# Two-layer convolution block on 8 cores: other orders of squares and logarithms, low halves on other engines, erf in pairs, an earlier w_c, 12 unread matmuls

## Chip, cores and metric

One Trainium2 chip, all 8 cores. Each core computes two of the sixteen images with the same program. The metric is the device time of the slowest core, in microseconds (us).

## What is computed

For `x` of shape (16, 56, 56, 384), with 32 groups of 12 channels:

```
n   = group_norm(x)
x_h = shift_rows(n) @ w_h + b_h           # channel c comes from the row SHIFTS[c % 8] above, -2 to 2
x_c = n @ w_c + b_c
a   = mean over the image of (2 x_h + x_c)
a   = gelu(a @ w_r1 + b_r1) @ w_r2 + b_r2 # exact gelu (erf); softmax over 3 gives gates per channel
x1  = x + (x_h*(a0 + a1) + x_c*a2) @ w_p + b_p
m   = group_norm(x1)
s   = sum of m over 5 columns
out = x1 + sum over 20 channels of s*s / (sum over 20 channels and 5 columns of m*m, times a border count)
```

## The kernel before, in words

**Data.** An image is 7 chunks of 8 rows (448 pixels); channels lie on the partitions in three tiles of 128. Numbers that feed a float16 product are split in a high half (rounded) and a low half (the rest), and a product is high·high + low·high + high·low.

**First layer by folding.** The gates depend on means of x alone. So each image is read once for its statistics, and `w_h` and `w_c`, scaled by the gates, are multiplied with `w_p` into one set of weights, the fold (6 parts of 9 matmuls of 384 columns, L1407 to L1422). Three parts take the gated `w_h`, three the gated `w_c`. ScalarE writes the high half of each part (L866), VectorE adds a diagonal to the last three in PSUM (L1173) and writes all low halves (L1179). Then x1 is 21 projections for each image (7 chunks by 3 channel tiles, 16 matmuls each, L1450), which ScalarE writes with the residual (`keep`, L897). For the first chunk VectorE first takes the mean from two extra columns (L1189 to L1195). Shifted copies of x (`sh`) are made by 16 DMAs for each chunk, 10 on SP's queue, 6 on GpSimd's (L606).

**Second layer.** For each chunk ScalarE squares (`z`, `stat`, L917), VectorE makes sliding sums by scans (`window` L1251, `energy` L1260), ScalarE squares the sums (`ssq`, L923), DMAs copy rows at the borders of the channel tiles (`edges`, L654), ScalarE scales them (`escale`, L934), VectorE makes their low halves (`edge`, L1277), TensorE sums over 20 channels (L1343, L1349; `dens` and `nums` in the last round), ScalarE takes the reciprocal by a logarithm and an exponential (`logs`, L949 and L952), and VectorE multiplies (L1292).

**What sets the order.** Five strings of words, written out by hand (L538 to L573), run through `rounds(do)`: every engine walks the same list and does its own part of each word, so a word's place sets the order on each engine's queue, SP's and GpSimd's among them. `ROUND_READ` reads image 0 and finds its gates, `ROUND_FOLD` is its fold, `ROUND_FIRST` projects it while the second layer starts on it and image 1 is read (`read:0` to `read:6`), `ROUND_BOTH` is the fold of image 1 and its projections beside the second layer of image 0, `ROUND_LAST` is the second layer of image 1.

**The start.** SP issues the loads in order: x of 7 chunks (in the order `READS` = 6 5 4 0 1 2 3) with w_h and w_r1 after the fourth, then two blobs of constants, w_c, biases, w_r2, w_p, and w_h once more. In `read:c`, VectorE takes statistics (L1009) and ScalarE writes the high half of x (L884). The low half is a subtraction: by GpSimd for reads 0, 1, 2, 4, 5, 6 (`BY_POOL`, L764), by VectorE for the others and for all of image 1 (L1017). `moments0` (L996 to L999, L984, L985) makes the moments, `norm0` sums them over groups on TensorE (L1307) and gives the normalisation; for image 0 TensorE then also does `branch(1, wc)` (L1316) and a product of biases (L1367). `hidden` is the product before gelu (L1384) and on VectorE the erf as a quotient of two polynomials (L1084, six steps of which each waits for the one before). After `pads0` ScalarE writes the high halves of w_r2 and w_p and scales both in place, and GpSimd subtracts for their low halves (L771). `gate` is the last product (L1394), the softmax, a column `u` of the biases, then the gated weights: ScalarE high halves (L849, L857) and gated w_c (L852), VectorE the rest (L1144, L1150, L1154). `bias` multiplies `u` with w_p (L1404). `place` moves means to the shifted order (L1325).

## Time and profile before

| | us |
|---|---|
| median of 3 runs (315.1 to 316.53) | 315.98 |
| the profiled execution | 316.31 |
| its span, first to last instruction of its slowest core (core 1) | 314.2 |
| spans of the 8 cores | 308.6 to 314.2 |
| busy in that span: TensorE / VectorE / ScalarE / GpSimd | 253.0 / 224.2 / 184.2 / 90.9 |

The profiled execution is 2.1 us longer than its span and 0.3 us above the median. PE is TensorE's matmuls, PEld its weight loads, DVE VectorE, ACT ScalarE, POOL GpSimd, SP the queue of SyncE. In a view in order of time, each line gives start, duration, engine, line, operation, what is written from what, and the count; brackets give the idle time of the engine before it and what ended it.

### The profile page before, as it was taken

How to read it: one execution, taken by the hardware profiler on the slowest of the kernel's cores; microseconds unless marked ns; L12 is line 12 of the kernel's file. 1: busy time of each engine (PE TensorE's matmuls, PEld its weight loads, DVE VectorE, ACT ScalarE, POOL GpSimd, SP SyncE). 2: the span in 40 equal slices, each digit the busy share in tenths (PEclk: the TensorE clock that was granted, in tenths of full speed). 3: DMA queues.
4: the chain of work that ended last, by engine and by line, in shares of the span. 5: the costliest groups of instructions: out<-in, count | busy, mean ns of one | idle time of the engine just before them, and what ended most of it. 6: DMA issues, size and time to landing. Idle time of an engine off the chain costs nothing.

```text
span 314.2 us, 4064 instructions; the slowest of 8 cores (308.6 to 314.2 us)
## 1 busy us (share of the span) xinstructions
PE 253.0 (81%) x1244; PEld 132.2 (42%) x1244; DVE 224.2 (71%) x448; ACT 184.2 (59%) x324; POOL 90.9 (29%) x139
## 2 busy tenths in 40 slices
PE   0051806998999599995699999999999998999970
PEld 0041803644454245553245554545555553534430
DVE  0878598468999964783796799959676567953334
ACT  2532526427666635477546978976767687745560
POOL 3839293004330011640203441311040402224210
PEclk9999999999999969999979999999999999999997
DMA  7998621047747704434911644675446814675765
GB/s 171 301 321 216 202 79 51 0 177 209 229 149 212 217 8 149 139 90 142 290 37 43 115 157 88 192 166 172 82 95 175 189 32 72 122 140 109 123 100 151
DMA packets 29746, 44.87 MB, mean 143 GB/s; under 512 B 7258, under 2 KB 25912, under 8 KB 29725
## 3 DMA queue, kind: packets, MB, share of 16 engines
...
q8 instruction: 10, 0.16, 0.2%
q14 instruction: 11, 0.09, 0.1%
...
## 4 chain that ended last, share of the span: by engine, by line
PE 38%; issue 19%; DVE 14%; DMA 12%; SPq 6%; ACT 6%; POOL 4%; ACTq 0%; POOLq 0%; DVEq 0%
PE ps_md L1450 20%; DMA stg<-in_xP 5%; PE ps_md L1343 4%; PE ps_nums L1343 4%; SPq L606 4%; DMA xin<-in_xP 4%; PE ps_nums L1419 3%; DVE ef L1084 2%; DMA edge<-arena 2%; POOL edge L654 2%; SPq L660 1%; PE ps_nums L1316 1%; PE ps_nums L1349 1%; PE ps_md L1349 1%; ACT x L897 1%
## 5 line engine op out<-in xcount | busy, mean ns | idle before, releaser
L1450 PE MATMUL ps_md<-hl,w 128*128 128x448 f16 (+1 forms) x378 | 80.2, 357 | 2.5 <-DVE w L1179 2.5
L606 POOL DMA_DIRECT2D sh<-hl x84 | 40.5, 491 | 99.5 <-PE ps_md L1450 88.9
L1450 PE MATMUL ps_md<-sh,w 128*128 128x448 f16 (+3 forms) x294 | 64.2, 358 | 4.8 <-ACT x L897 4.6
L1450 PEld LDWEIGHTS ps_md<-hl,w 128*128 128x128 f16 x378 | 37.2, 99 | 38.8 <-DVE w L1179 2.9
L897 ACT ACTIVATE x<-ps_md,yb 128x448 f32<-128x448 f32 x42 | 26.4, 628 | 41.2 <-PE ps_md L1450 25.8
L1450 PEld LDWEIGHTS ps_md<-sh,w 128*128 128x128 f16 (+1 forms) x294 | 28.3, 99 | 37.2 <-ACT x L897 7.1
L1251 DVE TENSOR_TENSOR_SCAN held<-x 128x464 f32<-128x464 f32 x30 | 31.5, 1105 | 0.0
L1343 PE MATMUL ps_md<-held,arena 128*128 128x448 f32 x60 | 26.7, 553 | 2.1 <-ACT arena L940 1.0
L1343 PE MATMUL ps_nums<-held,arena 128*128 128x448 f32 x60 | 26.8, 556 | 0.4 <-DVE held L1292 0.3
L1260 DVE TENSOR_TENSOR_SCAN held<-xq 128x464 f32<-128x464 f32 x21 | 22.0, 1103 | 2.4 <-DMA out_xP<-held 2.3
...
L923 ACT ACTIVATE held<-held,nb 128x464 f32<-128x464 f32 x30 | 18.2, 670 | 5.7 <-DVE held L1251 5.7
L1009 DVE BATCH_NORM_STATS2 st<-xin 128x6 f32<-128x448 f32 x27 | 15.1, 614 | 8.6 <-DMA xin<-in_xP 8.6
L934 ACT ACTIVATE edge<-edge,rs 38x928 f32<-38x928 f32 x10 | 10.7, 1067 | 15.3 <-DMA edge<-arena 6.6
L1316 PE MATMUL ps_nums<-held 128*128 128x96 f32 x18 | 4.2, 427 | 18.9 <-DMA held<-in_w_r 18.9
L917 ACT ACTIVATE xq<-x,nb 128x464 f32<-128x464 f32 x27 | 17.7, 671 | 0.0
L1277 DVE TENSOR_TENSOR edge<-edge 64x928 bf16<-64x928 f32 x10 | 11.9, 1195 | 7.6 <-ACT edge L934 7.4
L917 ACT ACTIVATE xin<-x,nb 128x464 f32<-128x464 f32 x24 | 16.1, 673 | 1.1 <-ACT xin L917 1.0
L1343 PEld LDWEIGHTS ps_nums<-held,arena 128*128 128x128 f32 x60 | 11.4, 194 | 10.5 <-issue 9.4
L1419 PE MATMUL ps_nums<-arena,xin 128*128 128x384 f16 (+1 forms) x72 | 14.3, 360 | 1.2 <-DVE xin L1144 0.9
L1343 PEld LDWEIGHTS ps_md<-held,arena 128*128 128x128 f32 x60 | 11.0, 189 | 9.2 <-issue 7.7
L1284 DVE SCALAR_TENSOR_TENSOR held<-ps_nums,held 128x448 f32<-128x448 f32 x15 | 9.2, 616 | 5.9 <-ACT held L943 5.9
...
## 6 DMA issues: line engine op xcount, KB each, us to landing
...
```

The source lines that it names most:

```text
L606: eng.dma_start(sh[row:row + EACH, SLOT[c], parts, 2:2 + CPX], hl[place:P:SHIFT_PERIOD, tiles, src_parts, a:a + CPX]).then_inc(ready[SLOT[ ...
L897: nc.scalar.activation(x1_rows(n, CHUNKS * i + c), pixels(ps_m[m % 2][:, a:a + CPX]), ACT.Identity, bias=yb[:, n:n + 1], scale=1.0 / WS).t ...
L917: nc.scalar.activation(to, x1[:, c % RING, n, LEAD:ROW], ACT.Square, bias=nb1[:, img, n:n + 1], scale=1.0, **total).then_inc(ready, 1)
L923: ins = nc.scalar.activation(sums(c)[:, kt, :], sums(c)[:, kt, :], ACT.Square, bias=nb5[:, c // CHUNKS, kt:kt + 1], scale=1.0)
L934: nc.scalar.activation(e, e, ACT.Copy, scale=rs2[0:EDGE_N, c // CHUNKS, KT:KT + 1]).then_inc(s_es, 1)
L1009: ins = nc.vector.bn_stats(st0[:, kt, d, :], src[:, kt, :])
L1251: nc.vector.tensor_tensor_scan(sums(c)[:, kt, :], x1[:, c % RING, kt, LEAD:ROW], x1[:, c % RING, kt, 0:SLAB], 0.0, ALU.add, ALU.subtract). ...
L1260: nc.vector.tensor_tensor_scan(energies(c)[:, kt, :], squares(c)[:, kt, LEAD:ROW], squares(c)[:, kt, 0:SLAB], 0.0, ALU.add, ALU.subtract). ...
L1277: nc.vector.tensor_tensor(high(down), up, high(up), ALU.subtract).then_inc(s_el, 1)
L1343: nc.tensor.matmul(bank(done, n, q), bands[done // CHUNKS][:, n, :], windows(slots[done % CHUNKS][:, q, n, :]), start=True, stop=False)
L1419: last = nc.tensor.matmul(fold_ps[c % len(fold_ps)][0:rows_n, 0:C], left[:, t, lp, kt * P:kt * P + rows_n], wp16[:, t, rp, :], start=(e == ...
L1450: last = nc.tensor.matmul(ps_m[m % 2][:, 0:CPX + e], w16[0:k_rows, f, wpart, n * P:(n + 1) * P], rhs, start=(t == 0), stop=(t == len(terms ...
```

## The change

1. **Loads.** w_c is loaded ahead of the last three chunks of x; the blob of zeros and ones comes in two loads, the second (its part that is not needed for the group sums of x) behind w_p.
2. **Setup.** TensorE does `branch(1, wc)` right behind `branch(0, wh_in)`, and ScalarE copies both after the last read.
3. **Low halves.** w_r2's and w_p's low halves are made by VectorE in one instruction each (scale and subtract), w_r2's behind `norm0`, w_p's in `gate`; ScalarE's two scalings in place are gone. For x, read 5's low half is VectorE's, in `gate` behind the gated weights; read 6's stays GpSimd's and waits for all six gated halves (`low`). The shifts of chunks 0, 1 and 2 of image 0 follow: chunk 0 first, chunk 1 behind read 5's half, chunk 2 behind read 6's.
4. **erf in pairs.** The polynomials are evaluated in three levels (t, t², t⁴) with five instructions, two of them beside another.
5. **u** is computed behind the gated weights; `bias` stands between fold:4 and fold:5 (for image 0 in `ROUND_FOLD`, for image 1 as `bias@0` in `ROUND_BOTH`); `place` on VectorE (`placed`) stands behind fold:0 for image 0.
6. **12 matmuls** (128x384, bf16) into an unread bank stand on TensorE's queue between the last product of `gate` and fold:0 (`warm`). Each fold part takes its three high·high terms first, then low·high, then high·low; only the last need w_p's low half.
7. **Words moved.** `read:0` and `read:1` of image 1 one keep later; `read:6` and `moments0` behind `keep:4.1`; `norm0` behind `project:5.1`; `gate` behind `project:6.1`; squares `stat:5.1` to `stat:6.2` around it, two of them now between fold parts; `vsum`, `vprod`, `rs2`, `escale` and `edge` of the second fold later.
8. **Last round.** ScalarE's order for each chunk is logarithm, `escale` of the next chunk, exponential (before: `escale`, logarithm, exponential). The first `dens` takes its banks in the order in which they come free.

```diff
         ROUND_READ = ("read:0 read:1 read:2 read:3 read:4 read:5 read:6 moments0 lost norm0 split:0 pads0 hidden place:0 "
-                      "shift0 gate bias",)
-        ROUND_FOLD = ("fold:0 fold:1 cols fold:2 fold:3 fold:4 fold:5",)
+                      "shift0 gate warm low",)
+        ROUND_FOLD = ("fold:0 placed:0 fold:1 cols fold:2 fold:3 fold:4 bias@-1 fold:5",)
         ROUND_FIRST = (
-            "project:0.0 keep:0.0 read:0 project:0.1 keep:0.1 read:1 project:0.2 keep:0.2 apart1 project:1.0 mean1 "
+            "project:0.0 keep:0.0 shift2 project:0.1 keep:0.1 read:0 project:0.2 keep:0.2 apart1 read:1 project:1.0 mean1 "
...
-            "read:6 z:3.0 window:3 project:4.0 z:3.1 keep:4.0 z:3.2 moments0 lost project:4.1 keep:4.1 project:4.2 "
+            "z:3.0 window:3 project:4.0 z:3.1 keep:4.0 z:3.2 project:4.1 keep:4.1 read:6 moments0 lost project:4.2 "
             "keep:4.2 ssq:3 store:4",
-            "project:5.0 keep:5.0 norm0 split:1 project:5.1 stat:4.0 stat:4.1 stat:4.2 keep:5.1 place:1 project:5.2 hidden "
+            "project:5.0 keep:5.0 project:5.1 norm0 split:1 stat:4.0 stat:4.1 stat:4.2 keep:5.1 project:5.2 place:1 hidden placed:1 "
             "keep:5.2 store:5 edges:0 energy:3",
-            "pads0 project:6.0 stat:5.0 keep:6.0 gate shift0 shift:2 project:6.1 keep:6.1 stat:5.1 stat:5.2 "
-            "project:6.2 stat:6.0 stat:6.1 keep:6.2 bias store:6 edges:1",
+            "pads0 project:6.0 stat:5.0 keep:6.0 stat:5.1 project:6.1 gate shift0 shift:2 stat:5.2 keep:6.1 "
+            "stat:6.0 project:6.2 keep:6.2 store:6 edges:1",
         ROUND_BOTH = (
-            "staged cols fold:0 stat:6.2 fold:1 fold:2 vsum:0 fold:3 fold:4 vprod:0 rs2:0 escale:0 fold:5 z:4.0 z:4.1 z:4.2 "
-            "edge:0 clear window:4 project:0.0 keep:0.0 energy:4 escale:1 tile:0.0 project:0.1 keep:0.1 edge:1 ssq:4 "
-            "z:5.0 tile:0.1 z:5.1 z:5.2 window:5 project:0.2 keep:0.2 apart1 tile:0.2 ssq:5 edges:2",
+            "staged cols fold:0 fold:1 fold:2 stat:6.1 fold:3 stat:6.2 fold:4 vsum:0 bias@0 fold:5 z:4.0 z:4.1 z:4.2 clear window:4 "
+            "project:0.0 vprod:0 keep:0.0 rs2:0 escale:0 edge:0 escale:1 project:0.1 keep:0.1 energy:4 "
+            "tile:0.0 edge:1 ssq:4 project:0.2 keep:0.2 apart1 z:5.0 tile:0.1 z:5.1 z:5.2 window:5 tile:0.2 ssq:5 edges:2",
         ROUND_LAST = (
-        ) + tuple(f"edges:{d + 2} escale:{d + 1} dens:{d} logs:{d} nums:{d} edge:{d + 1} ratio:{d} " +
+        ) + tuple(f"edges:{d + 2} dens:{d} logs:{d} escale:{d + 1} exps:{d} nums:{d} edge:{d + 1} ratio:{d} " +
...
-        BY_POOL = (0, 1, 2, 4, 5, 6)
+        BY_POOL = (0, 1, 2, 4, 6)
+        LATER = (5, 6)
...
             load_w(wr1, w_r1, s_w)
+            load_w(wc[:, :, :], wcT, s_wc)
             for c in range(4, CHUNKS):
                 load_x(c)
...
+                if what == "low":
+                    pool.wait_ge(s_gl, NF)
+                    low_by_pool(LATER[1])
...
+                        nc.vector.scalar_tensor_tensor(wr16[:, 1, :], wr2, WS, wr16[:, 0, :], ALU.mult,
+                                                       ALU.subtract).then_inc(s_wlo, 1)
...
-                    for t in range(1, len(ERF_TOP)):
-                        nc.vector.scalar_tensor_tensor(ef[:, :], src, hp[:, 2:3], coef[:, t, :],
-                                                       ALU.mult, ALU.add).then_inc(s_erf, 1)
-                        dve.wait_ge(s_erf, (len(ERF_TOP) - 1) * (i + 1) + t)
-                        src = ef[:, :]
+                    step(nc.vector.scalar_tensor_tensor(ef[:, :, :], coef[:, 1, :, :], t2, coef[:, 0, :, :], ALU.mult,
+                                                        ALU.add))
+                    step.then(nc.vector.tensor_tensor(hp[:, 5:6], t2, t2, ALU.mult))
...
+                    if i < 0:
+                        dve.wait_ge(s_whi, 2)
+                        nc.vector.scalar_tensor_tensor(wp16[:, :, 1, :], wp_in, WS, wp16[:, :, 0, :], ALU.mult,
+                                                       ALU.subtract).then_inc(s_wlo, 1)
...
+                    if i < 0:
+                        dve.wait_ge(s_hi, CHUNKS)
+                        d = READS[LATER[0]]
+                        nc.vector.tensor_tensor(x_chunk(0, d, 1), x_loaded(0, LATER[0]), x_chunk(0, d, 0),
+                                                ALU.subtract).then_inc(s_lat, 1)
...
+                elif what == "warm":
+                    for _ in range(WARM):
+                        nc.tensor.matmul(ps_m[0][:, 0:C], one16[:, 0:P], one16[:, 0:C], start=True, stop=True)
...
-                    terms = [(t, lp, rp) for t in range(KT) for lp, rp in ((0, 0), (0, 1), (1, 0))]
+                    terms = [(t, lp, rp) for lp, rp in ((0, 0), (1, 0), (0, 1)) for t in range(KT)]
```

## Rows read from the trace of the kernel before

**Rows 1.** The page's slices: TensorE's busy tenths in forty equal parts

```profile
PE   0051806998999599995699999999999998999970
```

**Rows 2.** Stretches: busy us (xcount), PE PEld DVE ACT POOL; PEclk, DMA, GB/s

```profile
7.00:24.00 17.00, 4.16 (x18) 3.92 (x18) 12.82 (x22) 7.92 (x7) 10.22 (x4) 1.00 0.98 312
...
81.00:91.00 10.00, 9.90 (x53) 4.83 (x52) 9.97 (x14) 6.99 (x14) 3.04 (x7) 1.00 0.59 195
...
101.00:110.00 9.00, 5.05 (x27) 2.39 (x25) 8.97 (x14) 6.17 (x11) 0.00 (x0) 0.95 0.74 235
110.00:120.00 10.00, 9.91 (x50) 4.64 (x51) 5.73 (x15) 4.19 (x9) 2.86 (x6) 0.70 0.09 26
...
150.00:160.00 10.00, 6.97 (x24) 2.87 (x23) 8.47 (x19) 3.92 (x7) 2.34 (x1) 0.85 0.80 245
...
170.00:228.00 58.00, 58.00 (x268) 29.50 (x267) 49.24 (x72) 44.38 (x85) 14.20 (x26) 1.00 0.56 136
```

**Rows 3.** Chain that ended last, its start: start us, us, what

```profile
6.85 17.08 DMA stg<-in_xP
...
26.45 0.89 DVE tmp L998
27.36 2.66 DVE mp L999
...
31.10 3.99 PE ps_nums L1316 x18
...
35.90 1.93 PE ps_p L1384 x12
...
39.36 4.74 DVE ef L1084
```

**Rows 4.** GpSimd beside it: start us, us, engine, line, op, out<-in

```profile
27.26 2.73 POOL L764 TENSOR_TENSOR hl<-stg,hl 128x1344 f16<-128x1344 f32 x1
...
39.39 4.68 POOL L771 TENSOR_TENSOR arena<-held,arena 96x1152 f16<-96x1152 f32 x2 [5.63 <-ACT held L795]
```

**Rows 5.** DMA issues, first 62 us: KB of each, us to landing

```profile
arena<-in_wcT SPq DMA_DIRECT2D x1, 576.0 KB, 16.6
```

**Rows 6.** In order of time, around the first fold, erf of image 1 last

```profile
48.79 1.57 DVE L1144 SCALAR_TENSOR_TENSOR xin<-arena,gA,xin 128x352 f16<-128x352 f32 x3
...
50.51 6.52 PE L1419 MATMUL ps_nums<-arena,xin 128*128 128x384 f16 x27 [0.86 <-DVE xin L1144]
...
62.59 0.62 DVE L1179 SCALAR_TENSOR_TENSOR w<-ps_nums,rsw,w 128x384 f16<-128x384 f32 x1 [0.65 <-ACT w L866]
...
64.51 0.16 DVE L1189 TENSOR_SCALAR cols<-ps_md 128x2 f32<-128x2 f32 x1 [1.30 <-PE ps_md L1450]
...
68.50 1.55 DVE L1017 TENSOR_TENSOR stg<-xin,stg 128x1344 f16<-128x1344 f32 x1
...
128.07 1.23 DVE L1084 SCALAR_TENSOR_TENSOR ef<-ef,hp,cst 96x2 f32<-96x2 f32 x5
```

**Rows 7.** In order of time, projections of image 0; brackets: idle before, releaser

```profile
78.71 3.15 DVE L1251 TENSOR_TENSOR_SCAN held<-x 128x464 f32<-128x464 f32 x3
...
106.86 1.31 ACT L884 CAST hl<-xin 128x1344 f16<-128x1344 f32 x1 [2.48 <-DMA xin<-in_xP]
...
110.09 2.80 PE L1450 MATMUL ps_md<-sh,w 128*128 128x448 f16 x7 [4.04 <-ACT x L897]
```

**Rows 8.** In order of time, the second fold

```profile
145.36 0.62 DVE L1179 SCALAR_TENSOR_TENSOR w<-ps_nums,rsw,w 128x384 f16<-128x384 f32 x1 [4.55 <-ACT w L866]
...
155.24 0.74 PE L1450 MATMUL ps_md<-hl,w 128*128 128x450 f16 x3 [2.46 <-DVE w L1179]
```

**Rows 9.** In order of time, the last round

```profile
278.10 1.36 ACT L949 ACTIVATE held<-ps_md,tinyc 128x1344 f32<-128x1344 f32 x1
...
279.60 2.49 PE L1343 MATMUL ps_md<-held,arena 128*128 128x448 f32 x6 [0.26 <-ACT held L949]
...
299.66 2.49 PE L1343 MATMUL ps_md<-arena 128*128 128x448 f32 x6 [1.11 <-ACT arena L949]
```

More of the change, by code:

```diff
@@ L103, in constant_blob @@
                 put(f"slab{k}{m}", np.pad(near, ((0, 0), (0, P - len(members)))), 1)
+    at["for_x"] = (0, sum(b.shape[1] for b in blobs[1]))
     box = ((c[:, None] >= c[None, :] - LOW) & (c[:, None] <= c[None, :] + HIGH)).astype(np.float64)
@@ L136, in constant_blob @@
     put("lost_share", (lost.sum(1) / H)[:, None])
-    put("erf", np.repeat(np.stack([ERF_TOP, ERF_LOW], 1).reshape(1, -1), P, 0))
+    pairs = np.array([ERF_TOP[::-1] + (0.0,), ERF_LOW[::-1] + (0.0,)]).reshape(2, 4, 2)
+    put("erf", np.repeat(pairs.transpose(2, 1, 0).reshape(1, -1), P, 0))
     consts, ones = (np.concatenate(b, 1) for b in blobs)
@@ L620, in shifts @@
         def shifts(eng, what, c, n, i, moves, ready):
-            if what == "moments0" and i < 0:
-                eng.wait_ge(s_pf, CHUNKS)
-                eng.wait_ge(s_pl, len(BY_POOL))
-                shift(eng, 0, 1, moves, ready)
-            elif what == "shift0":
+            if what == "shift0":
                 eng.wait_ge(s_pad, i + 2)
+                if i < 0:
+                    eng.wait_ge(s_pf, CHUNKS)
+                    eng.wait_ge(s_pl, READS.index(1))
                 shift(eng, i + 1, 0, moves, ready)
                 if i < 0:
-                    shift(eng, 0, 2, moves, ready)
+                    eng.wait_ge(s_lat, 1)
+                    shift(eng, 0, 1, moves, ready)
+            elif what == "shift2":
+                eng.wait_ge(s_pl, len(BY_POOL))
+                shift(eng, 0, 2, moves, ready)
             elif what == "shift":
@@ L671, in _ @@
             sp.dma_start(cst[:, :], blob).then_inc(s_const, 16)
-            sp.dma_start(one16[:, :].bitcast(f32), ones).then_inc(s_one, 16)
-            load_w(wc[:, :, :], wcT, s_wc)
+            half = at["for_x"][1]
+            sp.dma_start(one16[:, 0:half].bitcast(f32), ones[:, 0:half // 2]).then_inc(s_one, 16)
             for n, b in enumerate((b_h, b_c, b_p)):
@@ L681, in _ @@
             load_w(wp_in, w_p, s_wp)
+            sp.dma_start(one16[:, half:].bitcast(f32), ones[:, half // 2:]).then_inc(s_one2, 16)
             load_w(wh[:, :, :], whsT, s_ws)
@@ L760, in do @@
                 elif what == "read" and i < 0:
[L762 to L771 removed]
+                    if c in BY_POOL and c not in LATER:
+                        low_by_pool(c)
                 shifts(pool, what, c, n, i, REST_MOVES, s_shr)
@@ L847, in do @@
                     act.wait_ge(s_wc, 16)
+                    act.wait_ge(s_pl, len([c for c in BY_POOL if c not in LATER]))
                     for kt in range(KT):
@@ L886, in do @@
                         branch(0, r_h, 2.0)
+                        branch(1, r_c, 1.0)
                 elif what == "keep":
@@ L950, in do @@
                                          scale=float(WINDOW_W)).then_inc(s_ln, 1)
+                elif what == "exps":
+                    r = ratio_all(c)
                     act.wait_ge(s_ln, GM + c - CHUNKS + 1)
@@ L1102, in do @@
                     nc.vector.tensor_tensor(pp[:, :, 2], pp[:, :, 1], halves[:, :, 1], ALU.subtract).then_inc(s_pp, 1)
-                elif what == "place":
+                elif what == "placed":
                     img, step = c, chains["place"]
@@ L1110, in do @@
                     dve.wait_ge(s_pl1, img + 1)
-                    step.then(nc.vector.tensor_reduce(placed[:, :], place_ps, AX.X, ALU.add))
+                    step.then(nc.vector.tensor_reduce(placed[:, :], place_ps[img], AX.X, ALU.add))
                     step.then(nc.vector.tensor_copy(cv[:, KT:2 * KT, 0, 0], placed[:, :]))
@@ L1353, in _ @@
             branch(0, wh_in)
+            pe.wait_ge(s_wc, 16)
+            branch(1, wc)
             def do(it, i):
@@ L1370, in do @@
                 elif what == "place":
+                    pe.wait_ge(s_one2, 16)
                     pe.wait_ge(s_pp, c + 1)
-                    group_sum(place_ps, pp, [("place", m) for m in range(KT)]).then_inc(s_pl1, 1)
+                    group_sum(place_ps[c], pp, [("place", m) for m in range(KT)]).then_inc(s_pl1, 1)
                 elif what == "mean1":
@@ L1473, in do @@
                         pe.wait_ge(s_me, GM * B)
-                    pe.wait_ge(s_ln, GM + c - CHUNKS)
-                    for n in range(KT):
-                        own_channels(c, n, 1)
+                        for n, free in ((0, 0), (2, GM - 1), (1, GM)):
+                            wait(pe, s_ln, free)
+                            own_channels(c, n, 1)
+                    else:
+                        pe.wait_ge(s_ln, GM + c - CHUNKS)
+                        for n in range(KT):
+                            own_channels(c, n, 1)
                     pe.wait_ge(s_el, c + 1)
```

94 lines of the change are left out of this document (49 added, 45 removed).

## The prediction

> **What bounds the kernel now.** I read the page's slices first, then the chain that ended last, then stretches, then the order of time wherever the chain changes engine. The slices [rows 1] show TensorE nearly full from the eighth slice to the thirty-third, with a dip in the nineteenth and twentieth. Nearly a fifth of the span lies ahead, where it is mostly idle. So there are three places where an order can give something: the start, the fold of image 1, the last round. The stretches [rows 2] sharpen this. From 170 to 228 TensorE is busy 58.00 of 58.00: a bound, which the change doesn't touch, so what is won ahead of it arrives at the end. But in 81 to 91 VectorE is as full (9.97 of 10), and from 101 to 110 it works 8.97 of 9 while TensorE has only 5.05. The middle has two bounds, and VectorE's is the harder. I count against the profiled execution's 316.3; the median lies 0.3 below.
>
> **The start, up to fold:0.** (a) w_c ahead of the last three x. The last x lands at 6.85 + 17.08 = 23.9 [rows 3], and everything waits for it. The queue moves 312 GB/s then, its DMAs 98% busy [rows 2]; 576 KB [rows 5] at that rate are 1.9 us: **+1.9**. Bounds: nothing (other loads shared that time) to +2.5 (smaller packets). The halved blob takes some of it back from the loads behind.
> (b) Two tiny VectorE instructions in `moments0` take 0.89 and 2.66 [rows 3], while such take about 0.2. GpSimd subtracts meanwhile, 2.73 from 27.26 [rows 4]; the second ends with it. The change takes reads 5 and 6 away from there. Read 4's subtraction, which stays, ends ahead of the moments, since one no longer queues behind it: (0.89 + 2.66) less 2 x 0.2 is **-3.2**.
> (c) TensorE's `branch(1, wc)`, 3.99 between the group sums and `hidden` [rows 3], goes ahead of them. VectorE's own chain to `hidden` takes most of that time, so only 1.3 are free, and the sum with the biases' product now has to wait for `hidden` (+0.2): **-1.1**. A new thing behind it is w_r2's low half on VectorE, 1152 columns. The trace has no such instruction; 352 columns take 1.57/3 = 0.52, 1344 take 1.55 [rows 6], so by columns 1.33. TensorE's `hidden` (1.93 [rows 3]) covers it; without that cover it costs its 1.33.
> (d) erf. One of its six steps takes 4.74 [rows 3] because GpSimd subtracts two halves for 4.68 [rows 4]. For image 1 five steps take 1.23 [rows 6]. So 4.5 go with GpSimd's two; the pairs save two or three of six steps, 0.6: **-5.1**.
> (e) `u` behind the gated weights: **-0.25**.
> Sum: fold:0 starts 7.75 earlier, at 42.75.
>
> **The first fold.** Its first 27 matmuls take 6.52 us [rows 6]. At the rate of the middle (448 columns in 9.90/53 = 0.187 [rows 2]) 384 columns take 0.16, 27 of them 4.3; the 2.2 above it are 12 to 14 matmuls at half the rate, so the fold starts at 1.2 GHz. The 12 unread ones take 12 x 0.32 = 3.8, and by my count TensorE has 4.1 between the last product of `gate` (38.65) and fold:0. They are free, the fold starts at 2.4 GHz: 1.9 less on TensorE. This isn't what sets the end, though. VectorE now has w_p's low half (1.33), read 5's (1.55, by the row of image 1 [rows 6]), `u` and `placed` (five and six tiny ones, 0.9 each) before or between its low halves of the fold. It works until 57.9 where it finished at 63.2 [rows 6]: 5.3 less. Project:0.0, read at 64.5 before [rows 6], now ends three matmuls (0.6) behind VectorE, at 58.5: 6.0 earlier. So **+1.75** of the start is given back here: the next thing that is late is VectorE.
> Queues: on SP chunk 1's ten shift DMAs wait for read 5's half (48.3) and issue for 6.5 us; the two x of image 1 stand behind them and are issued at 54.8 instead of 61.5, in time (read:0 comes at 62). GpSimd reaches `low` only after its six DMAs of chunk 1, at 51.3, and subtracts to 54.0, when chunk 2 may be shifted; project:2.0 wants it past 70. The subtraction of 2.7 lies beside VectorE's low halves, whose other operand is in PSUM. I take it as free. What the trace shows held ([rows 3, 4]) had both operands in SBUF. The Trainium skill (SBUF — State Buffer, Who interferes with whom) says that a VectorE instruction with two SBUF inputs contends with GpSimd's reads and one with a single input does not; by it the term is nothing as well, and the danger is GpSimd landing on `u` or `placed`, +2.7. The trace agrees with the first half, as (b) and (d) show.
> The clock. TensorE will stand between parts of project:0.0 from 54 to 58, working about 1.7 of 4. The stretch 150 to 160 had such a wait (2.5 before 155.24 [rows 8]) and its granted clock fell to 0.85 on average [rows 2]. I expect a fall here as well: a low stretch of some us with half the rate, **+1.0**, bounds 0 and 3.
>
> **Projecting image 0.** Read:0 one keep later: VectorE idles 2.4 for project:0.1 (16 matmuls at 9.90/53 = 3.0 [rows 2]) and then has read:0 and read:1 closer together; window:0 starts 5.1 earlier than 78.71 [rows 7], not 6.0: **+0.9**. From there VectorE is full, so moments0 comes 5.1 earlier, whatever TensorE does.
> Read:6. Before, ScalarE waits 2.48 for its x at 106.86 ahead of `keep:4.0`, so TensorE stands 4.04 until 110.09, and its clock falls: 7 matmuls take 2.80 [rows 7], twice the usual, mean 0.70 in the stretch [rows 2]; over 16 matmuls 3.0 are lost. With read:6 behind `keep:4.1` both go, some 7.0. VectorE's window:3 and read:6 only swap places. The group sums then wait 0.8 for VectorE, and `gate` behind energy:3 and project:6.1 comes out at the same place for both engines: **-6.5**. Bounds -3 (if VectorE's chain holds it) and -7.
>
> **The fold of image 1.** VectorE waits 4.55 for ScalarE's first high half [rows 8], as four squares and a keep stand ahead; TensorE then waits 2.46 for the last low half, behind rs2 [rows 8]. Now two squares come between parts and rs2 after. I trace -4.5 for the first eviction, less 2 for squares that now lie between parts: **-2.5**, bounds 0 and -4.5. VectorE keeps window:4 ahead of `edge:0`, so TensorE still waits some 2 us there.
>
> **The last round.** TensorE is bound with small waits: dens starts 0.26 late each time because ScalarE's logarithm (278.10) stands behind `escale`, and 1.11 late at the last [rows 9]. With the logarithm first: 6 x 0.2 + 1.1 = **-2.3**, bounds 0 and -3.5.
>
> **Sum.** 1.9 - 3.2 - 1.1 - 5.1 - 0.25 + 1.75 + 1.0 + 0.9 - 6.5 - 2.5 - 2.3 = -15.3; 316.3 - 15.3 = 301.0, against the median 300.7. I forecast **300.7**.
>
> **Rivals.** First, VectorE eats the start: w_p's and read 5's halves run into GpSimd's (+2.7), the first fold's gain shrinks, and in the middle only -3 comes from read:6 (+3.5). For: VectorE is full in 81 to 91 [rows 2]. Against: nothing of the second is new work for it. 300.7 + 6.2 = 306.9.
> Second, the orders are worth more: no clock fall (-1.0), window:0 keeps the whole 6.0 (-0.9), fold of image 1 -4.5 (-2.0): 296.8.
> Third, only the start counts: the later words move idle time about, as every engine that waits less meets the next wait; read:6 gives -3, the second fold and the last round nothing: 300.7 + 3.5 + 2.5 + 2.3 = 309.0.
> Fourth, slower: the clock. TensorE now runs through the middle with more short waits for VectorE. Each fall costs what the one at 110 did, 3.0 [rows 7]; the gain of 15.3 is eaten from the sixth on: 300.7 + 6 x 3.0 = 318.7. Against: between 81 and 91 TensorE has 9.90 of 10 [rows 2], far from a fall, and VectorE's lag leaves it gaps under 2 us. The Trainium skill (TensorE: Matmul & The Clock Gate, The HAM clock gate) makes the low clock the default from which activity releases the engine; by that the 12 matmuls might not be enough and cost 1.9 more on TensorE, which VectorE hides here.
> Fifth, the 12 matmuls change no clock: 1.9 on TensorE, hidden behind VectorE, so 300.7 still; no case of its own.
>
> **Numbers.** Forecast as said 0.5; the second 0.15; the first 0.15; the third 0.12; slower 0.03; the rest, about no change (read:6 worth nothing and the start's loads 4 us late), 0.05. The range for 8 in 10 reaches from 296.0 (a little past the second, for the bounds of the start) to 308.0; the third, the slower and the last case, 0.20 together, are left out above. A measurement tells 0.5% (1.6 us) from no change; faster 0.93 (the first four cases and a fifth of the last), same 0.04, slower 0.03.
>
> **What would show it.** Right: fold:0 at 42 to 43.5 with matmuls 0.16 apart; no VectorE instruction of 4.7 in erf; no wait of 4 us near 106 and no clock below 1 there; the second fold's first eviction without a wait of 4.5; dens without 0.26. Wrong: the last x later than 26.5; long instructions among `u` or `placed`; project:0.0 of image 0 ending after 60; VectorE with idle time in the middle while TensorE waits.

## The result

| | before | after |
|---|---|---|
| median of 4 runs each | 316.25 | 299.66 |
| ratio, 95% interval | | 0.949 (0.944 to 0.954) |
| profiled execution, its span | 316.31, 314.2 | 299.69, 297.8 (core 0) |
| spans of the 8 cores | 308.6 to 314.2 | 293.9 to 297.8 |
| granted clock, mean of each core | 0.954 to 0.983 | 0.957 to 0.970 |

The forecast was 300.7. The time moved by 16.6, the forecast had 15.3. How far the terms agree is another matter, so I cut the profiled execution of each kernel at the same six events on every core: fold:0 starts; VectorE first reads two columns of project:0.0 (L1189, after: L1214); the group sums of image 1 start; its fold starts; the product of `vprod:1` starts, which opens the last round; the end. The table has the times between the events, as means over the cores. In some executions (none of the changed kernel's, but all of a_read6, c_fill and c_window and six of seven of c_best) two or more cores run the later part at a lower clock (0.87 on the mean instead of 0.96) and end some 18 us later, and what follows compares only executions without that or, where cores are compared, the cores of dies (0 to 3, 4 to 7) without it.

| us, mean of cores | to fold:0 | to the first read | to the group sums | to fold of image 1 | to the last round | to the end | span |
|---|---|---|---|---|---|---|---|
| before (8) | 49.2 | 14.1 | 52.5 | 18.7 | 120.6 | 56.1 | 311.1 |
| after (8) | 42.0 | 15.1 | 52.5 | 16.2 | 116.9 | 53.3 | 296.0 |
| difference | -7.2 | +1.0 | 0.0 | -2.5 | -3.7 | -2.8 | -15.2 |

The second column is 13.3 to 14.9 before and 15.0 to 15.1 after on seven cores (15.6 on core 4): VectorE's own pace now. The third is 49.9 to 54.5 before and 51.7 to 53.4 after; core 1, whose rows the prediction read, is before the longest together with core 4. In the changed kernel the group sums stand one projection (some 3 us) later in the queue, so the third and fourth columns belong together: -2.5 for the middle.

**The start**, core 0 of the changed kernel in order of time (start us, us, engine, line, what, idle before and releaser); [rows 3, 4] are the lines of before, from its core 1:

```profile
25.21 1.31 ACT L889 CAST hl<-stg 128x1344 f16<-128x1344 f32 x1 [0.45 <-DMA stg<-in_xP]
27.71 0.16 DVE L1008 TENSOR_TENSOR tmp<-mp 128x3 f32<-128x3 f32 x1
27.91 0.17 DVE L1009 TENSOR_TENSOR mp<-mp,tmp 128x3 f32<-128x3 f32 x1
31.46 1.12 PE L1392 MATMUL ps_nums<-bias,held 128*96 128x1 f32 x6 [2.30 <-DVE bias L981]
32.21 1.35 DVE L1081 SCALAR_TENSOR_TENSOR arena<-held,arena 96x1152 f16<-96x1152 f32 x1
32.44 2.06 PE L1410 MATMUL ps_p<-hx,arena 128*96 128x1 f32 x12
34.61 0.15 DVE L987 TENSOR_TENSOR hconst<-ps_nums,br 96x1 f32<-96x1 f32 x1 [0.78 <-PE ps_p L1410]
35.55 0.22 DVE L1097 SCALAR_TENSOR_TENSOR ef<-cst,hp 96x8 f32<-96x8 f32 x1
35.88 0.22 DVE L1100 SCALAR_TENSOR_TENSOR ef<-ef,hp 96x4 f32<-96x4 f32 x1
36.20 0.22 DVE L1103 SCALAR_TENSOR_TENSOR ef<-ef,hp 96x2 f32<-96x2 f32 x1
37.90 4.00 PE L1426 MATMUL ps_md<-one 128*128 128x384 bf16 x12
42.22 5.21 PE L1450 MATMUL ps_nums<-arena,xin 128*128 128x384 f16 x27 [0.31 <-DVE xin L1153]
```

The reader is to see: the last x lands 1.3 later than the 23.9 of before; the moments' tiny instructions are short again; w_r2's low half takes 1.35 and lies beside `hidden`; erf has three steps of 0.22 and none of 4.7; the 12 matmuls take 4.00 in which TensorE waited anyway. Fold:0's first 27 take 5.21, where those of image 1 take 4.56, so this core does not begin it wholly at the high level.

**The first fold and what follows.** VectorE's last low half, its read of project:0.0, and the stop near 71:

```profile
50.45 2.75 POOL L740 TENSOR_TENSOR hl<-stg,hl 128x1344 f16<-128x1344 f32 x1
50.63 0.61 DVE L1204 SCALAR_TENSOR_TENSOR w<-ps_nums,rsw,w 32x384 f16<-32x384 f32 x1 [0.73 <-ACT w L871]
...
52.28 0.62 DVE L1204 SCALAR_TENSOR_TENSOR w<-ps_md,rsw,w 128x384 f16<-128x384 f32 x1 [0.65 <-ACT w L871]
...
55.81 0.62 DVE L1204 SCALAR_TENSOR_TENSOR w<-ps_nums,rsw,w 128x384 f16<-128x384 f32 x1 [0.65 <-ACT w L871]
56.48 0.74 PE L1485 MATMUL ps_md<-hl,w 128*128 128x450 f16 x3 [1.25 <-DVE w L1204]
57.26 0.16 DVE L1214 TENSOR_SCALAR cols<-ps_md 128x2 f32<-128x2 f32 x1 [0.84 <-PE ps_md L1485]
...
60.78 1.67 DVE L1019 BATCH_NORM_STATS2 st<-xin 128x6 f32<-128x448 f32 x3
...
69.66 1.68 DVE L1019 BATCH_NORM_STATS2 st<-xin 128x6 f32<-128x448 f32 x3 [0.89 <-DMA xin<-in_xP]
71.56 1.50 PE L1485 MATMUL ps_md<-sh,w 128*128 128x448 f16 x7 [1.99 <-ACT x L903]
72.72 3.15 DVE L1277 TENSOR_TENSOR_SCAN held<-x 128x464 f32<-128x464 f32 x3
...
100.29 1.50 PE L1485 MATMUL ps_md<-sh,w 128*128 128x448 f16 x7 [0.24 <-ACT x L903]
```

GpSimd's 2.75 lies beside VectorE's low halves and none is longer for it. Window:0 starts 6.0 earlier than in [rows 7], and the stop of 4.04 there is 0.24. In the chain that ended last the x of read:2 stands as `64.35 5.29 DMA xin<-in_xP`: it is issued once read:0 has left its buffer, and read:0 comes one keep later now.

**The fold of image 1** (to be laid beside [rows 8]), and the stop that took the place of the others:

```profile
131.23 1.78 DVE L1204 SCALAR_TENSOR_TENSOR w<-ps_nums,rsw,w 128x384 f16<-128x384 f32 x3 [2.05 <-ACT w L871]
...
138.74 0.74 PE L1485 MATMUL ps_md<-hl,w 128*128 128x450 f16 x3 [1.08 <-DVE w L1204]
...
145.14 1.01 PE L1369 MATMUL ps_md<-held,arena 128*128 128x448 f32 x2 [2.35 <-DVE edge L1303]
```

Before, core 1, the same wait for `edge:0`:

```profile
156.56 1.45 PE L1343 MATMUL ps_md<-held,arena 128*128 128x448 f32 x2 [0.57 <-DVE edge L1277]
```

VectorE's wait of 4.55 is 2.05, TensorE's of 2.46 is 1.08, and TensorE stands 2.35 for `edge:0` where it stood 0.57. On the mean of the cores the last low half ends 12.9 behind the start of this fold instead of 18.0, so 5.1 are won there; the whole stretch to the last round is 3.7 shorter, so 1.4 of them are lost again behind it. All eight cores have the stop of 2.35. Behind it the granted clock tells two groups of cores apart. Stretches of core 0, then of core 1 (columns as in [rows 2]):

```profile
146.00:148.00 2.00, 2.00 (x5) 0.92 (x4) 2.00 (x3) 1.51 (x4) 0.00 (x0) 0.50 0.28 74
148.00:150.00 2.00, 2.00 (x9) 0.85 (x7) 1.94 (x5) 1.52 (x3) 0.00 (x0) 0.65 0.23 66
...
146.00:148.00 2.00, 2.00 (x11) 0.85 (x9) 2.00 (x3) 1.88 (x4) 0.00 (x0) 1.00 0.25 74
148.00:150.00 2.00, 2.00 (x12) 1.16 (x11) 1.94 (x5) 1.06 (x2) 0.00 (x0) 1.00 0.15 47
```

Core 0 does 14 matmuls in these 4 us at the low level of the clock (1.2 GHz) for much of the time, core 1 does 23. Cores 0, 3, 5 and 7 fell so; from the first read of image 1's columns to the last round they need 101.6 to 102.8 (mean 101.9), the four others 99.9 to 100.3 (mean 100.1). The slowest core, which is the time, is one that fell; core 4, which did not, is the second slowest (297.4).

**The last round.** The sums over 20 channels follow each other at 2.88 (six matmuls in 2.42, then three for the edges), but for two that wait for VectorE, the second of them here:

```profile
283.05 2.42 PE L1369 MATMUL ps_md<-arena 128*128 128x448 f32 x6
286.76 2.49 PE L1369 MATMUL ps_nums<-arena 128*128 128x448 f32 x6 [0.68 <-DVE arena L1318]
```

Before, they were 2.88 apart at first as well, and 3.1 to 3.4 from 276 on, with waits of 0.26, 0.20 and, at the last, 1.11 for the logarithm [rows 9].

### The profile page after: what moved, and what is told of

Read it like the earlier page. It is cut to its first block, busy times and chain, and to the rows that moved or that the text cites. A ratio compares the mean times of both kernels' runs of the same rounds, so it can differ in the third digit from the quotient of the medians.

```text
span 297.8 us, 4086 instructions; the slowest of 8 cores (293.9 to 297.8 us)
## 1 busy us (share of the span) xinstructions
PE 250.4 (84%) x1256; PEld 131.6 (44%) x1256; DVE 217.3 (73%) x449; ACT 181.3 (61%) x322; POOL 83.7 (28%) x136
## 4 chain that ended last, share of the span: by engine, by line
PE 31%; DVE 25%; issue 20%; DMA 9%; ACT 6%; POOL 4%; SPq 3%; DVEq 0%; ACTq 0%; POOLq 0%
PE ps_md L1485 18%; DMA stg<-in_xP 5%; PE ps_nums L1369 5%; DVE held L1277 4%; PE ps_md L1369 4%; DVE held L1286 3%; DVE st L1019 3%; SPq L667 2%; DMA edge<-arena 2%; POOL edge L661 2%; DVE w L1204 2%; DMA xin<-in_xP 2%; ACT w L871 2%; PE ps_nums L1375 1%; DVE arena L1318 1%
## 5 line engine op out<-in xcount | busy, mean ns | idle before, releaser
L1485 PE MATMUL ps_md<-hl,w 128*128 128x448 f16 (+1 forms) x378 | 79.0, 352 | 2.6 <-DVE w L1204 2.6
L1485 PE MATMUL ps_md<-sh,w 128*128 128x448 f16 (+3 forms) x294 | 63.4, 355 | 3.0 <-ACT x L903 2.7
L1485 PEld LDWEIGHTS ps_md<-hl,w 128*128 128x128 f16 x378 | 36.6, 97 | 38.3 <-DVE w L1204 4.0
L1369 PE MATMUL ps_md<-held,arena 128*128 128x448 f32 x60 | 26.1, 544 | 2.3 <-DVE edge L1303 2.3
L1019 DVE BATCH_NORM_STATS2 st<-xin 128x6 f32<-128x448 f32 x27 | 15.1, 613 | 8.1 <-DMA xin<-in_xP 8.1
L1342 PE MATMUL ps_nums<-held 128*128 128x96 f32 x18 | 4.2, 427 | 17.9 <-DMA held<-in_w_r 17.9
L1286 DVE TENSOR_TENSOR_SCAN held<-xin 128x464 f32<-128x464 f32 x9 | 9.5, 1105 | 6.7 <-DMA out_xP<-held 6.7
L1450 PE MATMUL ps_nums<-arena,xin 128*128 128x384 f16 (+1 forms) x72 | 13.0, 337 | 1.4 <-DVE xin L1153 1.4
```

The costliest lines, as they stand in the source:

```text
L1019: ins = nc.vector.bn_stats(st0[:, kt, d, :], src[:, kt, :])
L1286: nc.vector.tensor_tensor_scan(energies(c)[:, kt, :], squares(c)[:, kt, LEAD:ROW], squares(c)[:, kt, 0:SLAB], 0.0, ALU.add, ALU.subtract). ...
L1369: nc.tensor.matmul(bank(done, n, q), bands[done // CHUNKS][:, n, :], windows(slots[done % CHUNKS][:, q, n, :]), start=True, stop=False)
L1450: last = nc.tensor.matmul(fold_ps[c % len(fold_ps)][0:rows_n, 0:C], left[:, t, lp, kt * P:kt * P + rows_n], wp16[:, t, rp, :], start=(e == ...
L1485: last = nc.tensor.matmul(ps_m[m % 2][:, 0:CPX + e], w16[0:k_rows, f, wpart, n * P:(n + 1) * P], rhs, start=(t == 0), stop=(t == len(terms ...
```

## The experiments

Twelve kernels. a_ ones are the changed kernel with one thing undone, b_ ones the kernel before with something of the change, c_ ones go on from the changed kernel. "Cores" is the mean span, with its standard error, over the cores of the dies described above, in all executions; of before it is 311.3 (104 core spans) and of after 296.0 ± 0.3. For a_read6 it is 298.5 ± 0.4 when single cores are chosen in place of dies.

| run | median | ratio to before, 95% | cores |
|---|---|---|---|
| a_read6 | – | | 298.9 ± 0.5 |
| a_fold2 | 303.94 | 0.9625 (0.959 to 0.966) | 299.7 ± 0.3 |
| a_last | 302.76 | 0.9597 (0.955 to 0.964) | 298.7 ± 0.4 |
| b_read6 | 315.75 | 0.9993 (0.997 to 1.001) | 311.0 ± 0.2 |
| a_gplow | 301.86 | 0.9516 (0.949 to 0.955) | 297.2 ± 0.3 |
| a_collide | 304.71 | 0.9632 (0.959 to 0.967) | 300.6 ± 0.3 |
| a_nowarm | 300.36 | 0.9483 (0.947 to 0.950) | 296.2 ± 0.3 |
| b_mid | 316.22 | 0.9994 (0.997 to 1.002) | 311.6 ± 0.2 |
| b_mid3 | 310.72 | 0.9819 (0.978 to 0.985) | 306.1 ± 0.3 |
| c_fill | – | | 295.2 ± 0.3 |
| c_window | – | | 296.4 ± 0.3 |
| c_best | 297.34 (one execution) | | 292.5 ± 0.4 |

### The middle: read:6 alone, and what it needs

In both edits `moments0` and `lost`, which need read:6, move with it.

```diff
 # a_read6: the changed kernel
-"z:3.0 window:3 ... project:4.1 keep:4.1 read:6 moments0 lost project:4.2 "
+"read:6 z:3.0 window:3 ... z:3.2 moments0 lost project:4.1 keep:4.1 project:4.2 "
 # b_read6: the kernel before
-"read:6 z:3.0 window:3 ... z:3.2 moments0 lost project:4.1 keep:4.1 project:4.2 "
+"z:3.0 window:3 ... z:3.2 project:4.1 keep:4.1 read:6 moments0 lost project:4.2 "
```

> The changed kernel with one word put back: read:6 ahead of z:3.0, so that ScalarE waits for the last x of image 1 ahead of keep:4.0. My theory (the wait of ScalarE is passed on whole to TensorE, and a fall of the clock follows): 299.7 + 6.5 = 306.2 us, that is a ratio of 1.02 to the changed kernel; near 95 to 100 us TensorE stands about 4 us for a keep, and the first seven matmuls behind it are 0.4 us apart. Rival (VectorE's own chain holds the middle anyway): at most +3, below 302.7, with the stop of TensorE there but the moments of image 1 at nearly the same time as in the changed kernel (107.9).

> The kernel before with one word moved: read:6 behind keep:4.1. My theory (the 4 us stop of TensorE near 110 and the low clock behind it go): 316.3 - 6.5 = 309.8 us, a ratio of 0.98. Rival (VectorE's chain holds the moments of image 1): -3, about 313.

Both fall short of the theory. Undone in the changed kernel, read:6 costs 2.9 ± 0.5 on the mean of the cores. TensorE's stop for the keep is not the 4 us expected: it is 1.5 to 1.6 on five of the six cores that can be compared, with no fall behind it, and 2.97 with a fall on the sixth. Core 0, then core 3:

```profile
99.89 1.50 PE L1485 MATMUL ps_md<-sh,w 128*128 128x448 f16 x7 [1.46 <-ACT x L903]
...
103.98 2.79 PE L1485 MATMUL ps_md<-sh,w 128*128 128x448 f16 x7 [2.97 <-ACT x L903]
```

Alone in the kernel before, read:6 gives nothing that can be measured (0.3). The trace of b_read6 tells why. The stop of 4.04 for ScalarE [rows 7] is gone, and some six microseconds later the next thing in TensorE's queue waits instead, the group sums, with half the clock behind it (seven matmuls in 2.77):

```profile
116.59 0.54 PE L1307 MATMUL ps_p<-mp,one 128*128 128x6 bf16 x15 [3.05 <-DVE mp L985]
117.00 2.77 PE L1450 MATMUL ps_md<-sh,w 128*128 128x448 f16 x7
```

So I moved the next word as well, and then the one behind it:

```diff
 # b_mid: b_read6 and
-"project:5.0 keep:5.0 norm0 split:1 project:5.1 stat:4.0 ... place:1 project:5.2 hidden "
+"project:5.0 keep:5.0 project:5.1 norm0 split:1 stat:4.0 ... place:1 project:5.2 hidden "
 # b_mid3: b_mid and
-"... keep:5.1 place:1 project:5.2 hidden "
+"... keep:5.1 project:5.2 place:1 hidden "
```

> The kernel before with read:6 behind keep:4.1, as in the run b_read6, and norm0 behind project:5.1 as well. There read:6 alone gave nothing: TensorE lost its stop of 4.04 and waited 3.05 for the moments of image 1 in its place, with the low clock behind it. Theory now (the two words are worth something only together, since VectorE's chain to the moments is the bound): the wait of 3.05 and the low clock go, 315.9 - 4.5 = 311.4 us. Rival (VectorE's chain from the moments to the gated weights of image 1 sets the second fold anyway, so that the projection put ahead of norm0 only moves): within 1 of 315.9.

> The kernel before with three words moved: read:6 behind keep:4.1, norm0 behind project:5.1 (both as in the run b_mid) and place:1 behind project:5.2. In b_mid the group sums no longer waited, but TensorE then stood 3.18 for the column that place:1 multiplies, and the clock fell behind it. Theory (one stop of some 3 us that is handed down the queue, 4.04 for ScalarE, 3.05 for the moments, 3.18 for place: only when the last of the three words is moved does TensorE keep working): the distance from the group sums to the second fold falls from 20.4 to about 16 us, and the time by 3 to 4.5 to about 312.5. Rival (the next product in the queue, hidden, then waits the same): within 1 of 316.

b_mid gave nothing either: the group sums no longer wait, the product of `place:1`, which needs VectorE's chain behind those sums, does:

```profile
119.56 0.28 PE L1325 MATMUL ps_md<-pp,one 128*128 128x3 bf16 x5 [3.18 <-DVE pp L1102]
```

With the third word the stop has nowhere left to go:

```profile
115.62 0.52 PE L1307 MATMUL ps_p<-mp,one 128*128 128x6 bf16 x15
116.00 1.49 PE L1450 MATMUL ps_md<-sh,w 128*128 128x448 f16 x7
...
119.31 0.28 PE L1325 MATMUL ps_md<-pp,one 128*128 128x3 bf16 x5
119.46 1.16 PE L1384 MATMUL ps_p<-hx,arena 128*96 128x1 f32 x12
120.94 1.50 PE L1450 MATMUL ps_md<-sh,w 128*128 128x448 f16 x7 [0.33 <-ACT x L897]
```

No stop above 0.33 in this stretch, no low clock, 5.5 us less; from the first read to the fold of image 1 the mean of the cores is 66.2, where before has 71.2, b_read6 70.7 and b_mid 71.4. All the gain came with the last of three moves, none with the first two. The theory of that run said 3 to 4.5: too little.

Cut once more, at the start of window:0 and at the start of VectorE's moments of image 1 (`moments0`), the traces show where the middle is won and lost (us, mean of the cores):

| | first read to window:0 | window:0 to the moments | the moments to the fold |
|---|---|---|---|
| before | 13.8 | 35.1 | 22.3 |
| b_read6 | 13.8 | 35.2 | 21.7 |
| b_mid | 14.1 | 35.2 | 22.1 |
| b_mid3 | 13.6 | 35.2 | 17.4 |
| after | 15.6 | 35.2 | 17.9 |
| a_read6 (6 cores) | 15.3 | 35.1 | 19.7 |

The second column is VectorE's own work, with 0.1 of idle time in it on every core, and none of these orders changes it. So TensorE's stop of 4.04 lay where VectorE was the bound: without it TensorE only comes to the moments earlier and waits there.

### The second fold, and the last round

```diff
 # a_fold2; stat:6.1 goes back ahead of project:6.2 as well
-"... fold:0 fold:1 fold:2 stat:6.1 fold:3 stat:6.2 fold:4 vsum:0 bias@0 fold:5 ... window:4 "
-"project:0.0 vprod:0 keep:0.0 rs2:0 escale:0 edge:0 escale:1 project:0.1 ..."
+"... fold:0 stat:6.2 fold:1 fold:2 vsum:0 fold:3 fold:4 vprod:0 rs2:0 escale:0 fold:5 ... edge:0 "
+"clear window:4 project:0.0 bias@0 keep:0.0 energy:4 escale:1 tile:0.0 project:0.1 ..."
 # a_last
-dens:{d} logs:{d} escale:{d + 1} exps:{d} nums:{d} edge:{d + 1}
+escale:{d + 1} dens:{d} logs:{d} exps:{d} nums:{d} edge:{d + 1}
```

> The changed kernel with the old order of the second fold: two more squares ahead of the first part, stat:6.2 behind fold:0, and vsum, vprod, rs2, escale between the parts, edge:0 ahead of window:4 (the bias sum stands behind project:0.0, as its bank is in use earlier). My theory (the order gives 2.5): 299.7 + 2.5 = 302.2 us; VectorE again waits 4 to 5 us for ScalarE's first high half, and the last low half is some 2.5 later than 138.1. Rival (a wait moved, nothing won): 299.7 within 0.7, since TensorE's stop for the edge near 144 is then shorter by what the fold ends later.

> The changed kernel with the old order of ScalarE in the last round: escale, logarithm, exponential. My theory (each round's sum over 20 channels then starts 0.2 later, the last 1.1 later): 299.7 + 2.3 = 302.0 us, with dens waiting 0.26 for the logarithm as before. Rival (the small waits are absorbed by the next one): 299.7 within 0.7.

Both are worth more than I said: the old second fold costs 3.7 ± 0.4 on the cores' mean (4.3 on the median), the old last round 2.7 ± 0.5 (3.1 on the median). In a_fold2 VectorE's first wait is 3.01 and not the 4 to 5 expected. The last low half is 4.1 later than in the changed kernel, and the first seven matmuls of project:0.0 run at half the rate:

```profile
137.73 2.67 PE L1485 MATMUL ps_md<-sh,w 128*128 128x450 f16 x7
...
142.20 0.62 DVE L1204 SCALAR_TENSOR_TENSOR w<-ps_nums,rsw,w 128x384 f16<-128x384 f32 x1 [0.65 <-ACT w L871]
...
144.20 0.99 PE L1369 MATMUL ps_md<-held,arena 128*128 128x448 f32 x2 [0.16 <-DVE edge L1303]
```

The stop for the edge is 0.16 there, as the rival said, but it gives back only a part. In a_last the later sums of the last round are 3.15 to 3.2 apart where the changed kernel has 2.88, the last waits 1.16 for the logarithm, and the round takes 55.9 (after 53.3, before 56.1).

### GpSimd beside VectorE

```diff
 # a_gplow: w_r2's and w_p's low halves by GpSimd again
+nc.scalar.activation(src, src, ACT.Copy, scale=WS)       # ScalarE
+nc.gpsimd.tensor_tensor(lo, src, hi, ALU.subtract)       # GpSimd, both
-nc.vector.scalar_tensor_tensor(..., WS, ..., ALU.mult, ALU.subtract)   # VectorE, both
 # a_collide: GpSimd's `low` ahead of its six issues for chunk 1
+eng.wait_ge(s_gl, NF)
+nc.gpsimd.tensor_tensor(x_chunk(0, READS[LATER[1]], 1), ...)
...
 if what == "low":
-    pool.wait_ge(s_gl, NF)
-    low_by_pool(LATER[1])
```

> The changed kernel with the low halves of w_r2 and w_p given back to GpSimd (ScalarE scales both in place again, GpSimd subtracts with two operands in SBUF). My theory (GpSimd's two-operand subtraction holds VectorE's tiny instructions in erf): the first fold starts 3 us later, +4.5 for one erf instruction of 2 to 4.7 us less w_p's 1.35 that VectorE no longer does; 299.7 + 3 = 302.7 us. Rival (the gain of erf came from the pairs, or ScalarE's and GpSimd's work is hidden): within 1 of 299.7, with no erf instruction above 0.5.

> The changed kernel with GpSimd's low half of read 6 moved ahead of its issues for chunk 1, so that it starts when the gated weights are done and lies beside read 5's half, u and placed on VectorE, whose operands are all in SBUF, in place of the fold's low halves, whose second operand is in PSUM. My theory (two-operand SBUF work is held, the fold's halves are not): one or two of VectorE's instructions among read 5's half, u and placed grow by up to 2.7 in all, and the last low half of the first fold is that much later; 299.7 + 2.5 = 302.2 us. Rival (GpSimd holds whatever VectorE does beside it, as much before as after the move, or nothing): within 0.7 of 299.7.

a_gplow lies between: fold:0 starts 1.9 later, the first fold is 1.0 shorter as w_p's half is off VectorE, and the cores' mean rises by 1.2 (median +2.2). One tiny product of erf starts and ends with GpSimd's second subtraction:

```profile
36.77 2.37 DVE L1111 TENSOR_TENSOR hp<-hp 96x1 f32<-96x1 f32 x1
```

```profile
36.77 2.36 POOL L787 TENSOR_TENSOR arena<-held,arena 128x1152 f16<-128x1152 f32 x1 [1.41 <-ACT held L808]
```

Only one of the two subtractions falls on such an instruction. Beside the other (2.37 from 32.99) VectorE first waits and then, from 34.66, has instructions with an operand in PSUM or with one input, and they take 0.15 to 0.21. So what is held is 2.2 and not 4.5. In a_collide the subtraction starts while VectorE makes read 5's half:

```profile
45.69 1.55 DVE L1175 TENSOR_TENSOR hl<-held,hl 128x1344 f16<-128x1344 f32 x1
47.16 2.70 DVE L1178 TENSOR_TENSOR u<-gA,cols 128x3 f32<-128x3 f32 x1
49.78 0.15 DVE L1179 TENSOR_TENSOR u<-gB,cols 128x3 f32<-128x3 f32 x1
```

```profile
45.85 3.99 POOL L636 TENSOR_TENSOR hl<-stg,hl 128x1344 f16<-128x1344 f32 x1 [8.98 <-DVE xin L1170]
```

VectorE's 1.55 isn't longer; GpSimd's 2.75 is, by 1.24, a little less than the 1.39 for which VectorE's still ran. Then `u`, of three elements a partition, is held until GpSimd ends: 2.70. To the first read it is 18.1 on the mean of the cores instead of 15.1, and 1.5 more follow to the group sums; the time is 5.0 more by the median, 4.6 by the cores. The theory had the place right and 2.5 of the first 3.0, and nothing of what comes behind it.

### The unread matmuls, and the clock

```diff
 # a_nowarm
-WARM = 12
+WARM = 0
 # c_fill: the changed kernel and, ahead of tile:0.0
+for _ in range(12):
+    nc.tensor.matmul(ps_den[1][:, 0:C], one16[:, 0:P], one16[:, 0:C], start=True, stop=True)
 # c_window
-"... window:4 project:0.0 vprod:0 keep:0.0 rs2:0 escale:0 edge:0 escale:1 project:0.1 ..."
+"... project:0.0 vprod:0 rs2:0 escale:0 edge:0 window:4 keep:0.0 escale:1 project:0.1 ..."
```

> The changed kernel without the 12 unread matmuls. My theory (the first fold's matmuls are then 0.32 apart for some 12 to 14 of them, but VectorE sets the end of the fold): 299.7 within 0.7; the low halves of the fold end at the same distance from the first gated weights. Rival (TensorE's fold is on the path): +1.9, 301.6 us.

> The changed kernel with 12 more unread matmuls (128x384, bf16) on TensorE's queue between project:0.1 and tile:0.0 of image 1, where it stands 2.35 us for VectorE's edge:0. In the changed kernel the cores with a fall of the clock near 146 to 149 have 1.5 to 2.5 us more from there to the end than those without. Theory (the stop of 2.35 lets the clock fall, and the cores with a fall set the time): the low records near 146 are gone on all cores, the spans of all cores lie at 293 to 295.5, and the time is 299.7 - 2.0 = 297.7 us. Rival (the cores with falls differ for another reason, or the fall comes at the next stop): within 0.7 of 299.7.

> The changed kernel with VectorE's vprod, rs2 and edge:0 of the second fold ahead of window:4 (3.1 us). Theory (TensorE's stop of 2.35 for edge:0 is VectorE's order alone, and with it the fall of the clock goes): -1.7 for the stop and about -1 for the fall; 299.7 - 2.7 = 297.0 us. Rival (VectorE is the bound there too: keep:0.0 waits for window:4 to free its ring of x1, so TensorE stands as long a little later): within 0.7 of 299.7.

a_nowarm is as fast as the changed kernel (core means 296.2 and 296.0), so the 12 matmuls win nothing that can be measured. TensorE's first 27 matmuls take 7.09 on its core 0, where they take 5.21 with the 12, so these give TensorE 1.9; the first read comes 15.1 behind fold:0 in both. In c_fill none of the four cores that can be compared shows a low record near 146, and TensorE's stop is 0.41 behind the 12 matmuls instead of 2.35:

```profile
144.00:146.00 2.00, 1.60 (x5) 1.00 0.72 184
146.00:148.00 2.00, 2.00 (x11) 1.00 0.15 36
148.00:150.00 2.00, 2.00 (x11) 1.00 0.28 80
```

That is the clock kept (core 0; columns: PE, PEclk, DMA, GB/s). It is worth 0.8 ± 0.4 on the mean of the cores, near the 0.9 that half of the cores times 1.8 gives, and 1.0 on the slowest core of a die. That is half of the 2.0 that I had expected; core 4 of the changed kernel, second slowest without a fall, shows that the slowest isn't slow by its clock alone. In c_window the stop for the edge is gone, and TensorE stands 1.90 for `keep:0.0` at the next projection, which waits for window:4:

```profile
145.71 2.37 PE L1485 MATMUL ps_md<-sh,w 128*128 128x450 f16 x7 [1.90 <-ACT x L903]
```

with the low clock on that core again. The rival was right: 296.4, nothing won.

### A version that goes on

```diff
 # c_best: c_fill, and in fold:c on VectorE the diagonal of the next part first
-if c >= KT:
-    dve.wait_ge(s_f, NF * i + c + 1)
-    kt = c - KT
+if KT - 1 <= c < NF - 1:
+    dve.wait_ge(s_f, NF * i + c + 2)
+    kt = c + 1 - KT
...
```

> The kernel of the run c_fill (the changed kernel with 12 more unread matmuls ahead of tile:0.0 of image 1) with one more edit: VectorE adds the diagonal of the next fold part ahead of the low half of the present one, so that ScalarE's next high half runs beside it and the two engines no longer wait for each other by turns (0.65 of idle time ahead of each low half of the last three parts). Theory (VectorE is the bound of the first fold since the change): from fold:0 to the last part of project:0.0 the first fold takes 12.2 us in place of 14.26 on every core; in the second fold TensorE's wait of 1.08 for the last low half goes; with the clock's -1 the time is 299.7 - 2.1 - 1.0 - 1.0 = 295.6 us. Rival (what the fold ends earlier is lost at the next wait, the one of 1.99 for ScalarE near 71, whose x comes by DMA): the first fold is 2 shorter but the moments of image 1 come less than 1 earlier, 297.5 us or more.

The waits of 0.65 by turns are gone:

```profile
51.41 0.62 DVE L1205 SCALAR_TENSOR_TENSOR w<-ps_md,rsw,w 128x384 f16<-128x384 f32 x1
51.94 0.35 DVE L1199 SCALAR_TENSOR_TENSOR ps_nums<-cst,sd,ps_nums 128x128 f32<-128x128 f32 x1
52.20 0.61 DVE L1205 SCALAR_TENSOR_TENSOR w<-ps_md,rsw,w 128x384 f16<-128x384 f32 x1
```

Fold:0 to the first read is 12.8 (15.1), the fold of image 1 to its first read 14.8 (15.9), and 0.7 is lost in the middle, where TensorE's stop near 70 is 2.60 on core 0 and 3.15 on core 2 instead of 1.99 and 1.71. The cores' mean is 3.5 ± 0.5 below the changed kernel's. The group sums come 1.7 earlier, between theory and rival. Its one execution in the table took 297.34, against 299.66: too few to show that its time as a whole is better.

## Why the prediction came out where it did

**The total was near, its terms less so.** I forecast -15.3 for the time. The time moved by -16.6 and the mean of the cores by -15.2; the difference is mostly that the slowest core stood 3.1 above the mean in the profiled execution before and 1.8 after, which the forecast had no term for. The terms written in the sum add up to -15.4, not -15.3. By steps, on the mean of the cores:

- **Start, (a) to (e), -7.75:** -7.2. (a) The last x is read 1.7 later (+1.9 forecast). (b) From there to the group sums 2.7 are gone (3.2). (c) To the end of `hidden` 1.1 are gone (1.1); w_r2's half took 1.35 (estimate 1.33), hidden. (d) To the last product of `gate` 4.9 are gone (5.1), (e) to fold:0 0.1 (0.25). None of the tiny instructions there is held any more. a_gplow bears out (d)'s mechanism with one subtraction's worth, not both; I didn't try (a), (b) or (c) alone, so these sizes rest on the trace.
- **First fold, +1.75:** +1.0. VectorE is the bound, as said: a_nowarm changes nothing, c_best shortens it. The term was 0.7 too large.
- **GpSimd's `low` at nothing:** right, in that it lies beside low halves from PSUM (0.61 at 50.63) and that `u` is what it would hold (a_collide). The Trainium skill (SBUF — State Buffer, Who interferes with whom) has VectorE instructions with two inputs in SBUF contend with GpSimd's reads, and those with at most one not. The trace agrees with both halves: `u` took 2.70, the low halves 0.61 and 0.62.
- **A clock fall in the first fold, +1.0:** one core of eight had it (core 4, 0.59 and 0.56 from 58 to 62). The 12 matmuls raised the clock: on core 0 it is 0.61 at 42 to 44 and 1.00 at 44 to 46, where a_nowarm has 0.50 up to 48. The Trainium skill (TensorE: Matmul & The Clock Gate, The HAM clock gate) makes the low level the default from which activity releases; the two traces agree.
- **Read:0 later, +0.9, and read:6, -6.5: the step that failed.** With the clock's +1.0 I had -4.6 from the first read to the fold of image 1; it is -2.5. I took the 4.04 stop and the low clock behind it as belonging to read:6. b_read6, b_mid and b_mid3 show that read:6 by itself gives nothing, and that the three words give 4.9 together. Of this the changed kernel keeps 2.5. The rest goes in two places: 2.0 between the first read and window:0, where b_mid3 has 13.6 and the changed kernel 15.6 (13.8 before, so the +0.9 was +1.8), and 0.5 between the moments and the fold (17.4 and 17.9). In the first place VectorE is idle for 3.9 instead of 2.0, part of it for the x of read:2 that comes late, and TensorE's stop near 71 is 1.35 to 3.02 on the eight cores. That read:0's place causes it rests on the trace; no run put read:0 back. VectorE idle while TensorE waits was one of my signs of being wrong. Two faults, then: the row that I priced was that of the core with the longest middle (73.3, mean 71.2), and a stop was put down to the word that it stood at. I had bounded read:6 by -3; only the case of no change held the nothing that b_read6 shows.
- **Fold of image 1, -2.5:** -3.7. The last low half comes 5.1 earlier in the fold, 2.5 of it by VectorE's first wait (4.55 to 2.05), so the 2 that I took off for squares between the parts were too much. Against that stands a term that the sum lacks. I wrote that TensorE "still" waits some 2 us for `edge:0`; in the kernel before `edge:0` stands ahead of window:4 and the wait is 0.57. The stop of 2.35 is new, and I charged nothing for it, nor for the clock that falls behind it on half of the cores.
- **Last round, -2.3:** -2.8, and a_last returns 2.7.

So what was too much in the middle (2.1) and at the start (0.6) was too little in the second fold and the last round (1.7) and in the first fold (0.7). That the total came out near is luck in this part. The rival by which the orders are worth more was right on the second fold, and the one that gives read:6 only 3 on the changed kernel (a_read6).

**What stays open:** which core falls behind the stop of 2.35 and why the others don't; why a_read6's stop is 1.5 on most cores where the kernel before has 2.9 to 4.2; and what putting read:0 back one keep would return.
